# Four graph layers: float32 column and row halves in place of float32r high and low parts, outside the attention heads

### What does this kernel compute?

```python
x = _layernorm(x + L0(x, adj))   # node-weight convolution
x = _layernorm(x + L1(x, adj))   # two rounds of relu(A z W)
x = _layernorm(x + L2(x, adj))   # 8 attention heads, then an output attention
x = _layernorm(x + L3(x, adj))   # hypergraph attention, 64 hyperedges

# L0: As = [I, A, 2 A A - I]
x_g = einsum('knm,bmc->bnkc', A_stack, x)
out = einsum('bnki,nkio->bno', x_g, einsum('nd,dkio->nkio', embedding, weight)) + b
# L1, twice
z = relu(einsum('bmf,fg->bmg', einsum('mn,bnf->bmf', A, z), weights[i]))
# L2: eight heads, leaky_relu of the concatenation, one more such layer, leaky_relu
s = einsum('bnd,bmd->bnm', h, h) * graph
a = softmax(where(s == 0, -1e16, s))
return einsum('bnm,bmd->bnd', a, h) + b
# L3: per hyperedge e
beta = sigmoid((h @ a_gn)[:, None, :] + (agg @ a_ge)[:, :, None])
all_he = elu(beta[..., None] * h[:, None] + (1 - beta[..., None]) * agg[:, :, None])
g = einsum('bne,benf->bnf', coefs1, all_he)
# then a two-way softmax between g and industry = (adj / deg) @ (x @ W_ind)
```

### What was edited?

`diffuse` takes float32 operands and writes the even and the odd chunks of the nodes to the two halves of the output rows; the splits and the folds go. The products with the weights use two row halves. The relu stage is rebuilt in the same way, adj gets a tile of its own and is loaded in the first stage. In the heads the leaky relu moves into ScalarE's read (`Prelu`), keys are made in another step, the turning of the input moves into the pass, and the last head is worked in two column halves. The hypergraph stage uses halves throughout, `add_up` writes 64 rows at a time, and VectorE makes the last sum of the loop. Small dummy products (`keep_busy`) are put at waits of TensorE, and two semaphore retirements move into norms.

```diff
-def diffuse(nc, k, pe, z, out, ready=None):
-    for mc in range(k.NC):
-        if ready is not None:
-            pe.wait_ge(ready, mc + 1)
-        for a in (k.at_hi, k.at_lo):
-            for half in range(k.N // 512):
-                cols = slice(half * 512, (half + 1) * 512)
-                last = nc.tensor.matmul(out[:, cols], z[:, mc, :, :].rearrange("p s f -> p (s f)"), a[:, mc, cols],
-                                        start=mc == 0 and a is k.at_hi, stop=mc == k.NC - 1 and a is k.at_lo)
+def keep_busy(nc, k, count, out=None):
+    for _ in range(count):
+        nc.tensor.matmul((k.wide[0] if out is None else out)[:, 0:P], k.ident[:, :], k.ident[:, :], start=True, stop=True)
+def diffuse(nc, k, z, out, chunks):
+    for c in chunks:
+        for t in range(2):
+            last = nc.tensor.matmul(out[half_rows(t), :].rearrange("p (j n) -> p j n", n=P), z[:, c, :], own_columns(k.at[:, c, :], t),
+                                    start=c == 0, stop=c == k.NC - 1)
     return last
...
-                def times_weights(c, orders):
-                    for i in orders:
-                        for part in range(2):
-                            for j in range(CH):
-                                last = nc.tensor.matmul(k.wide[c % 2][:, j * 512:(j + 1) * 512], stat[c % 2][:, i, :],
-                                                        w_split[:, i, part, j * 512:(j + 1) * 512], start=i + part == 0, stop=i == K - 1 and part == 1)
+                def times_weights(j, orders, parts=range(CH)):
+                    for i in orders:
+                        for col in parts:
+                            cols = slice(col * 512, (col + 1) * 512)
+                            for t in range(2):
+                                last = nc.tensor.matmul(y[j % 2][t][:, cols], turned_orders[i][half_rows(t), j * P:(j + 1) * P], w_raw[half_rows(t), i, cols],
+                                                        start=i == 0, stop=i == K - 1)
...
 # layer_norm
+                if then_exp:
+                    nc.scalar.preload_act_table(ACT.Exp)
...
+            if retired:
+                @block.gpsimd
+                def _(pool):
+                    nc.clear_and_free_semaphores(retired)
...
 # attention_pass
-                slots.append((done - 17, "keys", i))
-            slots += [(done + (1 if i < heads - 1 else 0), "sums", i), (done + 6, "mix", i)]
+                slots.append((done - 20 if i >= 2 else -1, "keys", i))
+            slots += [(done + (1 if i < heads - 1 else -1), "sums", i)] + [(done + 6, "mix", i)] * (i < heads - 1)
...
-                nc.scalar.activation(a.leaky[:, :], k.pair[:, :], ACT.Identity, bias=a.bh[:, i:i + 1]).then_inc(head_read, 1)
+                nc.scalar.activation(a.leaky[:, :], k.pair[:, :], ACT.Prelu, bias=a.bh[:, i:i + 1], alpha=LEAK).then_inc(leaky_ready, 1)
...
-            def leaky(i):
-                dve.wait_ge(head_read, i + 1)
-                nc.vector.scalar_tensor_tensor(out=a.leaky[:, :], in0=a.leaky[:, :], scalar=LEAK, in1=a.leaky[:, :], op0=ALU.mult, op1=ALU.max).then_inc(leaky_ready, 1)
...
+            weigh_last_values(0)
+            last_head(0)
+            weigh_last_values(1)
+            last_mix(0)
+            keep_busy(nc, k, 1, k.bank_u)
+            last_head(1)
+            turn_h2(0)
...
 # hypergraph_attention
-                def add_up(e, h):
-                    if h == 0:
-                        pe.wait_ge(p_done, e + 1)
-                    if e + h == 0:
-                        pe.wait_ge(messages_read, 2)
-                    last = nc.tensor.matmul(half(pair, h), w.fold_twice[:, :, :].rearrange("p t f -> p (t f)"), half(p_t[e % 2], h), start=e == 0, stop=e == EP - 1)
-                    if h == 1:
-                        last.then_inc(summed, 1)
+                def add_up(e):
+                    pe.wait_ge(p_done, e + 1)
+                    if e == 0:
+                        pe.wait_ge(messages_read, 1)
+                    for t in range(2):
+                        last = nc.tensor.matmul(pair[tile_of(t), 0:H2], k.fold[:, :], half(p_t[e % 2], t), start=e == 0, stop=e == EP - 1)
+                    last.then_inc(summed, 1)
...
                 for e in range(EP):
                     spread(fetches.index(("c", e)))
                     if e >= 1:
-                        add_up(e - 1, 0)
+                        add_up(e - 1)
                     if e + LEAD + 1 < EP:
                         spread(fetches.index(("beta", e + LEAD + 1)))
-                    if e >= 1:
-                        add_up(e - 1, 1)
                     other_work(e)
...
+                    if e == EP - 2:
+                        dve.wait_ge(e_done, EP)
+                        dve.wait_ge(p_done, EP - 2)
+                        nc.vector.tensor_tensor(u_t[(EP - 1) % 2], r_t[(EP - 1) % 3], e_t[(EP - 1) % 3], ALU.add).then_inc(last_u_done, 1)
```

More of the change, by code:

```diff
@@ L75, in node_weight_convolution @@
[L75 to L79, removed]
+        x_turned, xT_act, xT_dve, nbias_ready, bias_added = (sem(n) for n in ("x_turned", "xT_act", "xT_dve", "nbias_ready", "bias_added"))
@@ L143, in _ @@
[L143 to L163, removed]
+                def times_weights(j, orders, parts=range(CH)):
[5 more added lines that the diff above has]
+                                                        start=i == 0, stop=i == K - 1)
+                    return last
@@ new lines, in _ @@
+                pe.wait_ge(ident_ready, 1)
+                pe.wait_ge(x_loaded, 16)
+                for j in range(G):
+                    last = nc.tensor.transpose(k.wide[0][:, turned_at(j)], k.xn[:, 2 * j:2 * j + 2, 0, :].rearrange("p c f -> p (c f)"), k.ident[:, :])
+                last.then_inc(x_turned, 1)
+                for c in range(NC):
+                    pe.wait_ge(adj_loaded[c], 16)
+                    last = diffuse(nc, k, xn, prod[0], range(c, c + 1))
+                    if c >= NC - 2:
+                        keep_busy(nc, k, 3, k.pair)
+                    if c == 2:
+                        pe.wait_ge(bias_loaded, 32)
+                        for b in range(NC):
+                            nbias = nc.tensor.matmul(k.wide[1][:, b * O:(b + 1) * O], embT[:, b * P:(b + 1) * P], bias_sb[:, :], start=True, stop=True)
+                        nbias.then_inc(nbias_ready, 1)
@@ new lines, in _ @@
+                last.then_inc(prod_ready, 1)
+                pe.wait_ge(cheb1T_ready, 1)
+                for j in range(G):
+                    last = nc.tensor.transpose(k.pair[:, turned_at(j)], turned_orders[1][:, j * P:(j + 1) * P], k.ident[:, :])
+                last.then_inc(cheb1_turned, 1)
+                keep_busy(nc, k, 3)
+                pe.wait_ge(cheb1_act, 1)
+                pe.wait_ge(cheb1_dve, 1)
+                diffuse(nc, k, cheb1, prod[1], range(NC)).then_inc(prod_ready, 1)
@@ new lines, in _ @@
+                pe.wait_ge(w_loaded, 16 * 3)
+                pe.wait_ge(xT_act, 1)
+                pe.wait_ge(xT_dve, 1)
+                pe.wait_ge(bias_added, 1)
+                times_weights(0, (0, 1))
+                pe.wait_ge(cheb2T_ready, 1)
+                times_weights(0, (2,)).then_inc(y_ready, 1)
+                for j in range(1, G - 1):
+                    if j >= 2:
+                        pe.wait_ge(y_read, 2 * (j - 1))
+                    times_weights(j, range(K)).then_inc(y_ready, 1)
@@ L165, in _ @@
+                pe.wait_ge(y_read, 2 * (G - 2))
+                for col in range(CH):
+                    times_weights(G - 1, range(K), (col,)).then_inc(y_ready, 1)
+                for n in range(NC - 3, NC + 1):
+                    pe.wait_ge(summed_ready, n)
+                    keep_busy(nc, k, 4)
             @block.scalar
             def _(act):
[L167 to L171, removed]
@@ L180, in _ @@
[L180 to L186, removed]
@@ L188, in _ @@
[L188 to L192, removed]
-                    nc.scalar.activation(stat[c % 2][:, first:K, :].rearrange("p k n -> p (k n)"), tpos[c % 2][:, first * P:K * P], ACT.Copy).then_inc(stat_ready, 1)
+                act.wait_ge(x_turned, 1)
+                nc.scalar.activation(turned_orders[0][:, 0:Q], k.wide[0][:, 0:Q], ACT.Copy).then_inc(xT_act, 1)
@@ L355, in spread_degrees, with layer_norm @@
     for c in range(k.NC):
-        last = nc.tensor.matmul(k.pair[:, c * P:(c + 1) * P], k.rdeg[:, c:c + 1].broadcast_to([P, P]), k.ident[:, :], start=True, stop=True)
+        t, j = c % 2, c // 2
+        last = nc.tensor.matmul(k.pair[t * k.F:(t + 1) * k.F, j * P:(j + 1) * P], k.rdeg[:, c:c + 1].broadcast_to([P, k.F]), k.ident[:, :], start=True, stop=True)
     return last
 def copy_degrees(nc, k):
-    return nc.scalar.activation(k.rdeg_rows[:, :], k.pair[:, :], ACT.Copy)
-def layer_norm(nc, k, tag, products=None, read_products=None):
+    return nc.scalar.activation(k.rdeg_halves[:, :], k.pair[:, 0:k.N // 2], ACT.Copy)
```

(116 more changed lines are left out.)

585 lines of the change are left out of this document (263 added, 322 removed).

### What did one profiled run look like?

The page is one execution under the profiler, slowest core; times in us unless marked ns, Lnnn a source line. Parts: engine busy times, 40 slices in busy tenths (PEclk is TensorE's granted clock), DMA queues, the critical chain, the costliest instruction groups (busy, mean ns, idle before and its releaser), DMA issues. The chain is left out here.

```text
span 566.0 us, 6737 instructions; the slowest of 8 cores (558.6 to 566.0 us)
## 1 busy us (share of the span) xinstructions
PE 482.3 (85%) x2509; PEld 281.8 (50%) x2509; DVE 413.1 (73%) x539; ACT 302.5 (53%) x457; POOL 96.5 (17%) x59
## 2 busy tenths in 40 slices
PE   2799955838899999999999998886849989999992
PEld 1587744613454545454555545523535335565541
DVE  3435864438999898989898998149464998789964
ACT  4322120034776666677676777407532486788832
POOL 1000010000000000000000000000030366688950
PEclk9879968758999999999999999959958989999996
DMA  7981027012000000000000000000021000000000
GB/s 234 218 138 14 1 49 252 0 38 112 1 1 1 1 1 1 1 2 1 0 1 1 1 1 1 1 0 1 0 71 80 1 1 0 0 2 0 1 0 19
DMA packets 13535, 17.67 MB, mean 31 GB/s; under 512 B 8944, under 2 KB 10160, under 8 KB 13376
## 3 DMA queue, kind: packets, MB, share of 16 engines
q1 hardware_dynamic: 13504, 17.25, 11.9%
HBM read 16.98 MB, written 0.26 MB: 30 GB/s over the span
## 5 line engine op out<-in xcount | busy, mean ns | idle before, releaser
L668 DVE TENSOR_TENSOR l_scaled_scores<-wide,adj_rows 128x1024 f32<-128x1024 f32 x72 | 87.8, 1220 | 20.3 <-PE wide L481 19.5
L601 ACT ACTIVATE l_probs<-l_probs,l_neg_max 128x1024 f32<-128x1024 f32 x72 | 82.9, 1151 | 33.2 <-DVE l_neg_max L680 33.2
L612 ACT ACTIVATE l_probs_t<-pair 128x512 f32<-128x512 f32 x144 | 77.8, 592 | 31.6 <-PE pair L493 31.4
L493 PE MATMUL pair<-ident,l_probs 128*128 128x128 f32 x576 | 78.2, 279 | 16.1 <-ACT l_probs_t L612 8.7
L493 PEld LDWEIGHTS pair<-ident,l_probs 128*128 128x128 f32 x576 | 61.6, 141 | 55.2 <-ACT l_probs L601 30.0
L680 DVE CUSTOM_DVE_ANT_0 l_probs<-l_scaled_scores,l_probs 128x1024 f32<-128x1024 f32 x72 | 87.4, 1214 | 0.1
L481 PE MATMUL wide<-l_keys,l_xt 64*128 64x512 f32 x256 | 73.5, 654 | 0.7 <-ACT l_keys L640 0.7
L506 PE MATMUL spare<-l_probs_t,xn 128*64 128x256 f32 x480 | 65.0, 392 | 0.0
L675 DVE TENSOR_SCALAR l_probs<-l_scaled_scores 128x1024 f32<-128x1024 f32 x72 | 52.8, 734 | 3.6 <-PE pair L493 3.6
L506 PEld LDWEIGHTS spare<-l_probs_t,xn 128*64 128x64 f32 x480 | 29.1, 136 | 47.6 <-issue 33.7
L1076 ACT ACTIVATE adj_rows<-adj_rows,l_nagg_e 128x1024 f32<-128x1024 f32 x32 | 36.7, 1147 | 14.0 <-DVE adj_rows L1191 13.8
(11 more groups left out here) (268 smaller groups left out, 669.3 us busy)
## 6 DMA issues: line engine op xcount, KB each, us to landing
adj_rows<-in_adjT SPq DMA_DIRECT2D x8, 512.0 KB, 10.3
adj_rows<-in_adj SPq DMA_DIRECT2D x8, 512.0 KB, 10.8
adjT_early<-in_adjT SPq DMA_DIRECT2D x1, 2048.0 KB, 8.4
l_adjT_late<-in_adjT SPq DMA_DIRECT2D x1, 2048.0 KB, 8.0
l_w_raw<-in_weight SPq DMA_DIRECT2D x2, 768.0 KB, 18.7
l_whT<-in_WhT SPq DMA_DIRECT2D x2, 256.0 KB, 9.3
l_wh<-in_Wh SPq DMA_DIRECT2D x2, 256.0 KB, 6.3
l_maskT<-in_HT SPq DMA_DIRECT2D x2, 256.0 KB, 5.1
```

Of the source, the lines that this page charges most:

```text
L493: last = nc.tensor.transpose(k.pair[:, mc * P:(mc + 1) * P], a.probs[q % 3][:, mc * P:(mc + 1) * P], k.ident[:, :])
L601: nc.scalar.activation(a.probs[q % 3][:, :], a.probs[q % 3][:, :], ACT.Exp, bias=a.neg_max[:, col:col + 1], scale=-1.0, accum_out=a.sums[: ...
L612: nc.scalar.activation(a.probs_t[n % 2][:, h * G:(h + 1) * G, turned_columns(c)], turned_block[:, h * G:(h + 1) * G, :], ACT.Copy).then_in ...
L668: nc.vector.tensor_tensor(by_parity(a.scaled_scores[q % 2][:, :]), by_parity(k.wide[q % 2][:, :]), adj_by_parity(q % NC), ALU.mult).then_i ...
```

### What were the times without the change?

| what | value |
|---|---|
| time, median of 3 | 568.34 us (567.77 to 568.8) |
| the profiled execution | 567.8 us, span 566.0 us on its slowest core |
| TensorE busy | 482.3 us (85%) |
| VectorE busy | 413.1 us (73%) |
| ScalarE busy | 302.5 us (53%) |
| GpSimd busy | 96.5 us (17%) |
| end of the second `diffuse` and mixing of the relu stage | 112.1 us |
| TensorE busy, granted clock, 20 to 40 us | 17.3 of 20 us, 0.64 and 0.67 |
| TensorE busy, granted clock, 415 to 425 us | 4.8 of 10 us, 0.50 |
| TensorE, VectorE, GpSimd busy, 460 to 540 us | 79.6, 69.1, 63.6 of 80 us |

### What was expected?

TensorE was taken to set the hypergraph loop's pace, busy 79.6 of 80 us. Savings of 13, 3, 7, 7, 4, 3 and 6 us sum to 43 us: 568 - 43 = 525 us, between 510 and 546 us.

### Did it help?

Faster: a run takes 10.5% less time than it did.

The kernel became faster: the ratio of its time to the time before is 0.895 (0.891 to 0.900), which at 568.6 us before is 509.1 us (506 to 512). The forecast was 525 us, between 510 and 546 us, so the direction was right and the saving, 59 us, was under-sized by 16 us. In the profiled execution of the change one die had a lower clock, so the rows of after are those of core 3 on the other die, the core that the rows of before come from.

A forecast was written before the change was run, and what follows sets the result against it.

The forecast's parts named there:

- convolution: First stage: the chain between products (folds, splits, waits at a lowered clock) goes, saving 7 us.
- relu stage: Stage after the first norm: folds, splits and waits at a lowered clock between products go, saving 7 us.
- norms and moved blocks: In the norms: moved blocks and table loads save 4 us.
- heads, last head's halves, output pass: In the heads: the last head's column halves and VectorE's freed leaky relu save 3 us.
- hypergraph set-up: Before the hypergraph loop: fewer transpositions and cheaper messages save 6 us.
- hypergraph loop: Adding up falls from 2.1 to about 1.1 us a beat, VectorE becomes the limit, 32 beats save 13 us.
- its tail: Hypergraph loop's end: coefficient product's split goes, last sum leaves slower GpSimd, tail is shorter; 3 us together.
- The price of a half: First two stages: float32 in halves costs 0.27 us for 512 columns, 8.6 us a diffusion, about the same as before.
- The clock: First two stages: waits during which TensorE's clock fell to 0.64 go, counted within the two savings of 7 us.
- The heads: Attention heads: halves in the last head and the leaky relu taken off VectorE give 3 us.
- The loop: Hypergraph stage: TensorE sets beats of 3.03 us, adding up at 0.53 us an instruction; about 2.6 us a beat after.
- slower case: Halves run in turn at 0.53 us; four diffusions and weights cost 58 us more, near 596 us; slower: chance 0.05.

### Why was the prediction right in its direction and too small?

The main cause of the 59 us is that the chains between the products became short, in the first stages above all. Splitting every operand into two parts cost copies, subtractions and folds on the path between one product and the next; plain float32 in halves of the array needs none of them, and costs TensorE no more time because two halves run together. The run without dummy products shows that this is not the clock alone: at a lowered clock the stretch up to the first head's scores still fell from 129.0 to 102.3 us, and with dummies to 93.9 us. The number that shows that the halves run together: with the same instructions put one half after the other in the first two stages, the kernel took 529.6 instead of 509.1 us, and a diffusion 12.3 instead of 7.1 us. How the chains shortened is read from the timelines: from copy to next product 8.3 us became 1.9 us in the convolution, and 9.5 us became 2.5 us in the relu stage. By stages on the same core of both profiled executions, which saved 60.9 us, against the terms of the forecast (us):

| term of the forecast | forecast | measured |
|---|---|---|
| convolution | 7 | 14.3 |
| relu stage | 7 | 14.9 |
| norms and moved blocks | 4 | 5.9 |
| heads, last head's halves, output pass | 3 | 4.3 + 5.4 + 1.5 |
| hypergraph set-up | 6 | 4.3 |
| hypergraph loop | 13 | 8.8 |
| its tail | 3 | 1.5 |
| sum | 43 | 60.9 |

- **The price of a half.** This is the step that failed. The forecast divided the busy time of the heads' values by their count, 0.135 us for 256 columns, and doubled it: 0.27 us for 512 columns, 8.6 us for a diffusion. Measured were 0.22 us in the diffusions and 0.214 us in the weights. A column costs the same in both; the division was at fault. The values come in bursts of eight instructions, and the busy time of a burst also holds its slow start and the end of its last instruction. In a burst of 1.08 us before the change the pairs of instructions, one for each half, start at 187.07, 187.34, 187.56 and 187.77 us; once the burst runs they are 0.21 us apart, and twice that is the 0.42 to 0.43 us between pairs of 512 columns after the change. The forecast doubled the ends of the burst along with its columns. The 0.39 us that it read for an instruction with the low parts came from bursts of two, in part at half clock; at full clock it was 0.23 us. Three diffusions of 32 and the 96 instructions with the weights account for about 10 us (3 x 1.5 and 96 x 0.056 us) of the 15 us by which the forecast fell short in the first two stages of this core; the next point holds most of the rest.
- **The wait for adj, not seen.** Before, VectorE copied half of the first aggregate of the relu stage 4 us late, since degree sums ahead of it in its queue waited for a load. With these sums moved behind the copy alone, the kernel before became 3.9 us faster. The change loads adj during the convolution. The relu stage took from 34.2 to 39.7 us on the eight cores before, 33.0 to 34.4 us with the sums moved, and 24.9 to 25.2 us after the change, so the slowest core, which the metric counts, won more than the others.
- **The clock.** The forecast counted the waits at a lowered clock among the savings, without a size of its own for them. Holding it with dummy products turned out to be a small term: the change without them took 512.6 us, and the kernel before with them was 2.7 us faster than without, though its mean clock rose from 0.924 to 0.961. Much of the rise lay where copies and waits set the time: at the end of the last head the clock went from 0.83 to 1.00 on one core and the time only from 29.6 to 28.8 us. The Trainium skill, page "TensorE: Matmul & The Clock Gate", section "HAM oscillation — how this bites in real kernels", counts half of the throttled time of the kernel that it takes apart as cold penalty. The trace does not agree for this kernel: 0.037 of clock over some 560 us would be 21 us, and 2.7 us came back. That does not make the clock cheap in the first stages. In the relu stage before, the two diffusions and the first mixing were busy for 9.6, 10.2 and 3.4 us; at the pace of the same instructions at full clock (32 at 0.23 us, and 1.97 us) they would take 6.5 us less, an estimate from these rows. Dummies in the kernel before did not win this back, as the clock still fell in the long wait for adj (the mixing behind it took 3.64 us at 0.50). In the change without dummies the second diffusion took 7.1 us: there the shorter waits alone kept the clock up.
- **The heads.** The forecast gave 3 us to the last head's halves and to the leaky relu leaving VectorE. In the first seven heads the leaky relu was worth nothing: with it alone put back on VectorE there, the kernel took 509.9 us. What paid was the end of the last head with its own leaky relu, 29.6 to 24.2 us, read from the trace and not tried alone, and 0.86 us a head that the keys had stood in front of the scores, which the trace shows and the run leaves as the one explanation at hand.
- **The loop.** The mechanism was right: TensorE set the beat, and with the adding up 128 rows wide again the kernel took 517.2 us, 8 us more, 6.4 us of it in the loop. The size was too large. 28 beats in 85 us, 3.03 us each, mixed early beats of up to 5.0 us, which hold other work, with late ones of 2.65 us. And 0.53 us an instruction of the adding up counted overlapping time twice: the loop's four groups of products were busy for 29.6, 27.9, 26.7 and 26.5 us in those 85 us, 110.7 us in all. Late beats came down to 2.45 us, close to the 2.33 us of VectorE's two operations back to back (the shortest full beats take 2.32 and 2.33 us), and the loop won 8.8 us, not 13 us.
- **Do halves run together?** The forecast's slower case, halves one after the other at 0.53 us, did not come. Forced into that order in the first two stages, instructions of one half start 0.43 us apart, and the kernel took 529.6 us. The Trainium skill, page "TensorEngine Tiling (Array Packing)", section "Theoretical Speedup", says that a dimension of at most 64 allows up to twice the speed, and the trace agrees: a diffusion takes 12.3 us in turn, where four instructions of the second half still met the first, and 7.1 us in alternation.

What the runs leave open is the share of each removed copy, fold and split, and how much of their gain is waiting and how much TensorE at half clock behind a wait: those stages were read from the trace and not rebuilt one operation at a time.

### What carries over to other kernels?

Where operands are split for a cheaper product, count the chain that the split puts between products, not only TensorE's time; with 64 rows or columns, plain float32 in two alternating halves can cost the same and need no chain. Take the price of an instruction from the distance between starts in a running row of them, not from the busy time of short bursts divided by their count; where groups overlap, add their busy times up and compare the sum with the window. Take the pace of a loop from its late beats. Before holding the clock with dummy work, look for the wait that lets it fall, and whether TensorE sets the stretch at all.

### What did the hardware show unasked?

- By the records TensorE started products of one half of the array ahead of earlier ones of the other half: with the halves four instructions apart, the second half's products began at 37.44 us, beside the first of a group that the program puts ahead of them and before that group's second (37.87 us). The Trainium skill, page "TensorE: Matmul & The Clock Gate", section "The mechanism", has products start strictly in program order; these records differ, and the measurement decides, with the caution that a record's attribution is all there is.
- With dummy products in the kernel before, a mean clock higher by 0.037 (medians of both dies) gave 0.5% of time.
- Prelu among exponentials on ScalarE cost 1.09 us for a head, as Identity did before, and no table load stands next to it in the trace.
